# Edge attention: score fetches split in seven among the aggregations, register load and turned one-hot moved later

### What is the reference?

```python
s = scores_src[src] + scores_trg[trg]
s = jax.nn.leaky_relu(s, negative_slope=0.2)
s = s - jnp.max(s)
exp_s = jnp.exp(s)
denom = jax.ops.segment_sum(exp_s, trg, num_segments=N)
attn = exp_s / (denom[trg] + 1e-16)
weighted = proj[src] * attn[:, :, None]
out = jax.ops.segment_sum(weighted, trg, num_segments=N)
```

### What was edited?

Three moves inside `attend`. TensorE: `fetch(n + 2)` no longer stands ahead of the aggregations of step n, but is cut into seven pieces (six of two chunks, one of one) that follow aggregations 5 to 11; its waits stand ahead of the first piece. VectorE: the load of the tile numbers stands behind the first two scaling products. ScalarE: the turned one-hot of step n + 2 is built right behind the exponential of step n, ahead of the distance and the score rows of step n + 3, where before that of step n + 3 was built behind those.

```diff
 # ScalarE
                 for n in range(NG):
                     act.wait_ge(s_diff, n + 1)
                     act.activation(rows[n % 3][:, :, C:TW], diff[:, :, :], ACT.Exp).then_inc(s_exp, 1)
+                    if n + 2 < NG:
+                        one_hot_turned(n + 2)
                     if n + 3 < NG:
                         distance(n + 3)
                         score_rows(n + 3, (n + 3) % 2)
-                        one_hot_turned(n + 3)
 # VectorE
                 def step(n, w, lap):
-                    tiles = tiles_of(nc, mybir.EngineType.DVE, m.tile_dst, n)
                     dve.wait_ge(s_fetch, n + 1)
...
                     scale_rows(0)
                     scale_rows(1)
+                    tiles = tiles_of(nc, mybir.EngineType.DVE, m.tile_dst, n)
 # TensorE
-                def fetch(n, u):
-                    pe.wait_ge(s_hot_t, n + 1)
-                    pe.wait_ge(s_near, n * G + G)
-                    if n >= 2:
-                        pe.wait_ge(s_diff, n - 1)
-                    for g in range(G):
+                def fetch(n, gs):
+                    u = n % 2
+                    if gs[0] == 0:
+                        pe.wait_ge(s_hot_t, n + 1)
+                        pe.wait_ge(s_near, n * G + G)
+                        if n >= 2:
+                            pe.wait_ge(s_diff, n - 1)
+                    for g in gs:
                         mm = pe.matmul(p_f[u][:, 2 * H * g:2 * H * g + 2 * H], hot_t[:, g, :],
                                        near[u][:, g, :], start=True, stop=True)
-                    mm.then_inc(s_fetch, 1)
+                    if gs[-1] == G - 1:
+                        mm.then_inc(s_fetch, 1)
+                after = {g: range(2 * (g - 5), min(2 * (g - 5) + 2, G)) for g in range(5, 12)}
                 for n in range(NG):
-                    if n + 2 < NG:
-                        fetch(n + 2, n % 2)
                     for g in range(G):
...
                         pe.matmul(p_a[k % BANKS][0:P, 0:TW], hot[n % 3][:, g, :], rows[n % 3][:, g, :],
                                   start=True, stop=True).then_inc(s_agg, 1)
+                        if g in after and n + 2 < NG:
+                            fetch(n + 2, after[g])
```

More of the change, by code:

```diff
@@ L1138, in _ @@
                     score_rows(n, n % 2)
-                    one_hot_turned(n)
+                    if n < 2:
+                        one_hot_turned(n)
                 for n in range(NG):
@@ L1202, in _ @@
             def _(pe):
-                def fetch(n, u):
-                    pe.wait_ge(s_hot_t, n + 1)
-                    pe.wait_ge(s_near, n * G + G)
-                    if n >= 2:
-                        pe.wait_ge(s_diff, n - 1)
-                    for g in range(G):
+                def fetch(n, gs):
[6 more added lines that the diff above has]
+                    for g in gs:
                         mm = pe.matmul(p_f[u][:, 2 * H * g:2 * H * g + 2 * H], hot_t[:, g, :],
                                        near[u][:, g, :], start=True, stop=True)
-                    mm.then_inc(s_fetch, 1)
-                fetch(0, 0)
-                fetch(1, 1)
+                    if gs[-1] == G - 1:
+                        mm.then_inc(s_fetch, 1)
+                fetch(0, range(G))
+                fetch(1, range(G))
+                after = {g: range(2 * (g - 5), min(2 * (g - 5) + 2, G)) for g in range(5, 12)}
                 for n in range(NG):
-                    if n + 2 < NG:
-                        fetch(n + 2, n % 2)
                     for g in range(G):
```

### What did one profiled run look like?

The page is one execution under the profiler, slowest core; times in us unless marked ns, Lnnn a source line. Parts: engine busy times, 40 slices in busy tenths (PEclk is TensorE's granted clock), DMA queues, the critical chain, the costliest instruction groups (busy, mean ns, idle before and its releaser), DMA issues. The chain is left out here.

```text
span 8873.0 us, 91637 instructions
## 1 busy us (share of the span) xinstructions
PE 6289.9 (71%) x26678; PEld 4501.8 (51%) x26678; DVE 5174.0 (58%) x11530; ACT 1821.7 (21%) x4446; POOL 3495.7 (39%) x3440
## 2 busy tenths in 40 slices
PE   5876664666666666662878968888888888852792
PEld 2454553555555555551444433444677777742561
DVE  7889985555555555557433246666666555663233
ACT  0332232222222222221222200000122222211120
POOL 0000003666666666660000045555566565634105
PEclk8987776766676667675989989999899888885896
DMA  2120002444444444441002322222222222222223
GB/s 71 40 75 6 0 1 58 107 104 106 106 106 105 105 107 105 105 102 40 0 6 86 128 92 70 70 73 75 80 84 82 79 82 80 82 52 86 72 63 102
DMA packets 310168, 664.16 MB, mean 75 GB/s; under 512 B 77964, under 2 KB 173950, under 8 KB 303213
## 3 DMA queue, kind: packets, MB, share of 16 engines
q0 software_dynamic: 180352, 455.22, 20.1%
q1 hardware_dynamic: 129367, 203.60, 6.7%
HBM read 545.66 MB, written 112.70 MB: 74 GB/s over the span
## 5 line engine op out<-in xcount | busy, mean ns | idle before, releaser
L1856 POOL DMA_INDIRECT ag_rows<-table,row_src x1612 | 1593.4, 988 | 2250.8 <-POOLq L955 1098.3
L1098 POOL DMA_INDIRECT at_rows<-table,row_dst x1612 | 1658.1, 1029 | 905.7 <-issue 453.5
L1210 PE MATMUL at_p_f<-at_near,at_hot_t 125*128 125x16 f32 x3224 | 706.9, 374 | 886.8 <-DVE at_diff L1173 765.4
L1210 PEld LDWEIGHTS at_p_f<-at_near,at_hot_t 125*128 125x128 f32 x3224 | 697.1, 331 | 934.3 <-issue 855.4
L1192 DVE TENSOR_TENSOR acc<-acc,at_p_a 125x264 f32 x1612 | 687.7, 427 | 762.8 <-PE at_p_a L1226 619.2
L1226 PE MATMUL at_p_a<-at_rows,at_hot 128*125 128x264 f32 x3224 | 1039.3, 486 | 27.8 <-DVE acc L1192 12.4
L1226 PEld LDWEIGHTS at_p_a<-at_rows,at_hot 128*125 128x125 f32 x3224 | 747.4, 243 | 277.0 <-DVE acc L1192 60.9
L2216 PE MATMUL mo_p_e<-ag_rows,ag_hot 128*125 128x256 f32 x2192 | 672.0, 433 | 284.4 <-DVE acc L2061 230.5
L2061 DVE TENSOR_TENSOR acc<-acc,mo_p_e 125x256 f32 x1096 | 459.6, 419 | 601.8 <-PE mo_p_e L2216 312.6
L2216 PEld LDWEIGHTS mo_p_e<-ag_rows,ag_hot 128*125 128x125 f32 x2192 | 403.8, 205 | 499.7 <-DVE acc L2061 367.6
L1965 DVE TENSOR_TENSOR mo_prod<-mo_far,mo_twice 125x256 f32<-125x256 f32 x1600 | 579.9, 419 | 50.9 <-issue 44.2
(11 more groups left out here) (450 smaller groups left out, 9843.4 us busy)
## 6 DMA issues: line engine op xcount, KB each, us to landing
at_wide<-node_t SPq DMA_DIRECT2D x124, 406.2 KB
table<-rt_row SPq DMA_DIRECT2D x50, 1000.0 KB
at_rows<-table,row_dst POOLq DMA_INDIRECT x1612
ag_rows<-table,row_src POOLq DMA_INDIRECT x1612
moe_in<-ones SPq DMA_DIRECT2D x1, 13440.0 KB
ex_space<-moe_in SPq DMA_DIRECT2D x105, 128.0 KB, 2.2
moe_out<-ex_space SPq DMA_DIRECT2D x105, 128.0 KB, 1.7
table<-row SPq DMA_DIRECT2D x50, 128.9 KB
```

Of the source, the lines that this page charges most:

```text
L1098: pool.indirect_dma_start(out=rows[n % 3][:, g, :], out_offset=None, in_=m.table0, in_offset=bass.IndirectOffsetOnAxis(ap=row_i[:, n * G + ...
L1210: mm = pe.matmul(p_f[u][:, 2 * H * g:2 * H * g + 2 * H], hot_t[:, g, :], near[u][:, g, :], start=True, stop=True)
L1856: pool.indirect_dma_start(out=rows[:, i % RING, j, :], out_offset=None, in_=m.table1, in_offset=bass.IndirectOffsetOnAxis(ap=row_i[:, 2 * ...
```

### What were the times without the change?

| what | value |
|---|---|
| median time | 8950.28 us |
| profiled execution: its time / its span | 8874.88 us / 8873.0 us |
| TensorE busy, whole span | 6289.9 us (71%) |
| VectorE busy, whole span | 5174.0 us (58%) |
| GpSimd busy, whole span | 3495.7 us (39%) |
| first and last `at_zs` (L1168), 124 of them | 1467.9 us, 4038.2 us |
| mean granted TensorE clock, 1900 to 3900 us | 0.67 to 0.71 per stretch of 400 us |
| DMA, 1900 to 3900 us | busy share 0.41 to 0.42, 105 to 106 GB/s |
| the step shown below: VectorE's first addition (L1192) starts | 3017.89 us, after 4.87 us idle |
| its last one-hot part (L1154) ends | 3027.69 us |

### What was expected?

TensorE was taken as the pace: 13.9 us of fetch and aggregations plus 0.8, 0.7, 1.3 and 1.2 us gave 17.9 us a step. Taking 17.8, 2.7 less, about 360 us over 124 steps gave 8590 us, range 8490 to 8700.

### Faster or slower?

Faster: a run takes 2.8% less time than it did.

The changed kernel takes 8695.9 us (median of 4 runs, 8679.16 to 8717.04) against 8951.58 us before (4 runs): a ratio of 0.9717, 95% interval 0.9692 to 0.9742, so about 255 us less. Its profiled execution took 8699.47 us, its span is 8697.5 us.

A forecast was written before the change was run, and what follows sets the result against it.

The forecast's parts named there:

- the limit that it named: In the attention step: TensorE, with the fetch among the aggregations, becomes the pace at 13.9 us.
- The register load leaves the chain: On VectorE: the tile-number load runs while two products execute (2.41 us), so its 2.12 us leave the step's serial chain.
- Aggregations start 4.1 us earlier: On TensorE: with the fetch no longer ahead, aggregations can start at about 3011.85 instead of 3016.0.
- The turned one-hot is built in time: On ScalarE: the turned one-hot is ready when needed, as the engine is mostly idle; no time given.
- TensorE becomes the pace, 13.9 us for fetch and aggregations: In the step: 8.24 us of aggregations plus 5.7 us of fetch on TensorE replace VectorE's 9.8 us.
- The estimate of 17.9 us: Step length: TensorE's 13.9 us plus about 0.8, 0.7, 1.3 and 1.2 us for the rest of the new chain.
- The gathers set a floor of 16.9 us: On GpSimd: gathers and gaps, (531.2 + 144.7) / 40, keep a step from going below 16.9 us.
- The clock falls in the gap and rises again: TensorE's clock: 0.50 after its idle gap, rising about 10 us after restart; expected the same with a 4 us gap.
- The feared slower kernel: TensorE's clock stays at 0.50 all step: step 21.4 us, kernel about 9060 us; chance of slower 0.04.

### Why was the prediction right in direction and too large in size?

The prediction gave 8590 us, range 8490 to 8700; measured are 8695.9 us, inside by 4 us. It expected 2.7 to 2.9 us less for a step; the step fell by 1.75 us, from 20.90 to 19.15. That the time still fell inside the range was luck in part: the limit that it named was not the one that set the step.

**The main cause of the measured outcome.** A step was one serial chain of VectorE and TensorE, with a register load of 2.12 us and a fetch of 5.7 us in it. Both were taken off it. What then sets the step is GpSimd: 13 gathers take 16.7 us, and once a step GpSimd has to stop for about 2.3 us, because the signal that it waits for, that an aggregation has read its rows, reaches it only when it has stood still for a while. TensorE's completion signals fall behind while GpSimd issues gathers and come out in a burst, in the changed kernel a median 1.9 us into the pause. 16.7 + 2.3 = 19.0 us. The stop's mean over steps did not go under 2.1 us in any kernel in which GpSimd gathered: it was 2.1 to 2.5 us in five of them, wherever the fetch stood (single stops went down to 1.65 us). With the row transfers issued by SyncE, of the same bytes but fixed rows, the step was 14.62 us and no burst remained; with the gathers kept and 1/33 of their bytes it stayed at 19.17 us.

**The register load leaves the chain (2.12 us).** Right: no idle time is left ahead of the score addition. Its worth was less than its length. Alone it brought 0.80 us a step (ratio 0.9854), as VectorE then waited 1.4 us longer for the first aggregation, whose signal was late.

**Aggregations start 4.1 us earlier.** Right by the rows: the first aggregation starts 1.3 us after the scaling does, where it was 5.3 us, and addition 0 had 4.96 us of idle time ahead of it and has 1.05 us. But 4.8 us came back at additions 6 and 7. This gain was given back, not realised.

**The turned one-hot is built in time.** Right: between 2300 and 3120 us no wait of TensorE ended with it.

**TensorE becomes the pace, 13.9 us for fetch and aggregations.** This step failed. TensorE had by its records finished aggregation 10 2.5 us before anyone heard of aggregation 6. With 11 of the 13 products of the fetch left out the step was 19.44 us; with the whole fetch behind aggregation 5 or behind the last it was 19.35 and 19.34 us. Neither amount nor place of the fetch changed the step by more than 0.3 us. Nor was the sum as large: with SyncE issuing the transfers TensorE was busy for 374.3 of 500 us, 10.9 us of a 14.62 us step, with all of the fetch and the aggregations in it. The fetch's share was 3.5 us and not 5.7, because most of its pieces ran at the upper clock (four records in 0.52 us, against 26 in 5.7 us at the lower). The estimate of 17.9 us came near only because another limit lay close to it.

**The gathers set a floor of 16.9 us.** The issue time was about right (16.7 us measured; the sum of 16.9 us took 516 gathers for 40 steps, they are 39.7, which makes 17.0), but the floor was mis-sized: it left out the pause of 2.3 us, and the floor was what set the step. The wait for aggregations, 3.6 us a step before, was read as slack that shrinks to nothing; most of it cannot be used up.

**The clock falls in the gap and rises again.** Right in kind: the clock still changes between 0.50 and 1.00, with a mean of 0.74 to 0.76 in the stage against 0.67 to 0.71. That it would rise about 10 us after TensorE starts again, as before, did not hold: between 1900 and 3100 us the rise came a median 4.5 us after a start that followed more than 2.5 us of idle time, against 9.4 us before. The feared slower kernel, with the clock at 0.50 throughout, did not come.

**The rest of the 255 us.** The stage explains 215 us between the two profiled executions. The other 40 us lie within what the stages behind it differ by from run to run (4834 to 4909 us). Also, the profiled execution of the kernel before was 77 us under its median, and no trace shows where its slower executions spend that time. No run here attributes the 40 us.

What stays open is how GpSimd's gathers hold TensorE's signals, and whether the products themselves end late with them: TensorE at times stands still between the two records of one aggregation until the signals come. It isn't a plain lock: in the same steps additions 0 to 5 follow their aggregations' records within 0.3 to 1.2 us (medians) while gathers run, and with two chunks of fetch left single late signals came out 3.5 to 4.3 us apart while GpSimd went on, one of them in the middle of a gather. The bursts were seen only with GpSimd gathering beside TensorE; what else has to come together for one is not shown.

### What carries over to other kernels?

When an engine's work moves off the chain and the wait turns up elsewhere with the same length, look at the engine that issues the gathers: here its issue time plus a stop of 2.1 to 2.5 us on average set the step in five variants, four of which differed in where or how much TensorE fetched and one in the bytes of a gather. Compare a consumer's start with the producer's record, not only with the profile's named releaser; five products 0.9 us apart whose signals lie within 0.31 us are not explained by the pace of its records. And before a wait of a gathering engine is counted as slack, make one run with its transfers issued by another queue.

### What did the hardware show that was not expected?

- TensorE's completion signals came about 10 us after its records (the fetch behind the last aggregation: records to 3008.66, signal at 3018.52) while GpSimd issued indirect gathers, and 12 us late with TensorE idle all that time (two chunks of fetch: last record to 2992.55, last signal at 3004.56). With no gathers on GpSimd the signals kept TensorE's own spacing: 0.88 us at the lower clock, 0.89 us with two chunks of fetch between aggregations at the upper.
- Held signals leave in order and close together: 0.04 us apart for two matrix records each, 0.08 us where four fetch records stand between aggregations.
- A gather of 128 rows costs GpSimd 1008 ns with 1056 bytes a row and 1010 ns with 32 bytes; the traffic (115 against 26 GB/s) changed the step by 0.02 us.
- 13 register loads on VectorE took 2.12 us on their own and nothing that shows when issued behind two products of 2.36 us together.
